# Heads stage: three tiles into PSUM, K and V in one product, four more waits on Pool

**Trace summary.** One profiled execution on the slowest core, in us unless ns is written; L12 is line 12 of the kernel. 1 busy time (PEld: TensorE's weight loads), 2 busy tenths in 40 slices (PEclk: granted clock), 3 DMA queues, 4 the chain that ended last, 5 costly groups with the idle time before them and its releaser, 6 DMA issues. The chain is left out here.

```text
span 5958.9 us, 72732 instructions
## 1 busy us (share of the span) xinstructions
PE 4290.5 (72%) x17616; PEld 2487.5 (42%) x17681; DVE 4362.8 (73%) x7837; ACT 2668.4 (45%) x8447; POOL 3940.6 (66%) x4927
## 2 busy tenths in 40 slices
PE   0577776768888867999655555555788877777776
PEld 0455554534444434666444432221333334444443
DVE  5677777878888869999767656665667766667666
ACT  0566676756666653555433332221223333333333
POOL 1555555668888850000388878887888667777777
PEclk9888888889999988999755555555878777677667
DMA  9333334534434438999643435555556432221120
GB/s 354 110 100 98 100 106 133 145 86 94 94 90 94 90 68 233 286 286 285 169 93 82 93 69 111 108 109 113 139 147 155 123 102 71 70 70 57 57 67 12
DMA packets 755026, 725.11 MB, mean 122 GB/s; under 512 B 520032, under 2 KB 527138, under 8 KB 745520
## 3 DMA queue, kind: packets, MB, share of 16 engines
q1 hardware_dynamic: 464224, 513.22, 30.9%
q0 software_dynamic: 101440, 90.01, 8.4%
q10 hardware_dynamic: 188944, 117.24, 6.4%
HBM read 450.28 MB, written 273.76 MB: 122 GB/s over the span
## 5 line engine op out<-in xcount | busy, mean ns | idle before, releaser
L1442 POOL DMA_INDIRECT df_hs<-u,keep_idx x392 | 400.0, 1021 | 769.0 <-POOLq L250 700.2
L833 POOL DMA_INDIRECT t<-keep_ptr_pay,keep_scat_ptr x392 | 408.4, 1042 | 404.5 <-DVE den_df L690 152.0
L1442 POOL DMA_INDIRECT hd_gat<-u,keep_idx x392 | 472.4, 1205 | 165.2 <-issue 117.7
L2005 POOL DMA_INDIRECT out_x<-hd_x,keep_scat_out x392 | 444.8, 1135 | 131.8 <-issue 119.3
L938 POOL DMA_INDIRECT sc_xg<-t,keep_gather x392 | 425.8, 1086 | 109.5 <-issue 70.4
L1442 POOL DMA_INDIRECT ml_gat<-u,keep_idx x392 | 394.0, 1005 | 98.2 <-issue 68.4
L1442 POOL DMA_INDIRECT pr_gat<-sd,keep_idxsd x392 | 402.3, 1026 | 84.4 <-issue 68.5
L1431 PE MATMUL at_ps_m<-at_vx,keep_msg_twice 128*128 128x512 f32 x784 | 361.4, 604 | 22.7 <-DVE at_vx L1322 22.7
L2149 PE MATMUL hd_ps_h<-keep_weights,hd_xb 128*128 128x128 f32 x784 | 253.1, 424 | 161.3 <-DVE hd_wn L2092 110.1
L710 ACT ACTIVATE den_dh<-den_dc,den_dn_rstd 128x64 f32<-128x64 f32 x1176 | 300.8, 335 | 63.3 <-DVE den_dn_rstd L236 56.4
L2149 PEld LDWEIGHTS hd_ps_h<-keep_weights,hd_xb 128*128 128x128 f32 x784 | 201.3, 315 | 276.1 <-DVE hd_wn L2092 163.9
(11 more groups left out here) (318 smaller groups left out, 13014.3 us busy)
## 6 DMA issues: line engine op xcount, KB each, us to landing
u<-den_dh SPq DMA_DIRECT2D x196, 256.0 KB
t<-tab_row ACTq DMA_DIRECT2D x98, 272.0 KB, 11.2
tab_x<-in_x SPq DMA_DIRECT2D x98, 256.0 KB
den_dx<-in_x SPq DMA_DIRECT2D x98, 256.0 KB
out_x<-den_dx SPq DMA_DIRECT2D x98, 256.0 KB
sc_et<-in_etype_row SPq DMA_DIRECT2D x98, 256.0 KB
at_v<-vt SPq DMA_DIRECT2D x196, 128.0 KB
at_et<-in_etype_row SPq DMA_DIRECT2D x98, 256.0 KB
```

The source lines that it names most:

```text
L833: pool.indirect_dma_start(pairs, bass.IndirectOffsetOnAxis(ap=e.scat_ptr[:, c:c + 1], axis=0), e.ptr_pay[:, c, :], None, bounds_check=NP * ...
L1442: pool.indirect_dma_start(gat[i][:, u, :], None, table, bass.IndirectOffsetOnAxis(ap=idx_all[:, c:c + 1], axis=0), bounds_check=rows - 1, ...
L2005: pool.indirect_dma_start(e.out, bass.IndirectOffsetOnAxis(ap=e.scat_out[:, c:c + 1], axis=0), x4[i][:, u, :], None, bounds_check=NP - 1, ...
```

**Starting point.**

| what | us |
|---|---|
| measured, median of 3 runs (lowest to highest) | 5961.36 (5960.4 to 5969.82) |
| the profiled execution: own time, span of the trace | 5960.71, 5958.9 |
| busy over the whole span: PE, DVE, ACT, POOL | 4290.5, 4362.8, 2668.4, 3940.6 |
| `heads` from 5500 to 5900 us, 400 us: busy PE, DVE, ACT, POOL | 311.89, 274.98, 151.59, 316.02 |
| same stretch: granted TensorE clock, share of the DMA engines | 0.71, 0.18 |
| 5000 to 5900 us, 76 steps: DVE's sum of squares (L189), reciprocal (L199) | 30.0, 13.6 |
| 5000 to 5900 us: PE's product for k (L2172), for v (L2174) | 106.1, 106.8 |

**Reference program.**

```python
q = (feats @ Wq + bq).reshape(n, H, D)          # H = 4 heads, D = 16
k = (feats @ Wk + bk).reshape(n, H, D)
v = (feats @ Wv + bv).reshape(n, H, D)
score = jnp.sum(k[src] * q[dst], axis=-1)
score = jnp.exp(jnp.clip(score / SCALE, -5.0, 5.0))
wv = jax.ops.segment_sum(v[src] * score[..., None], dst, num_segments=n)
z = jax.ops.segment_sum(score, dst, num_segments=n)
wv = wv / (z[..., None] + 1.0)
o = wv.reshape(n, OH) @ Wo + bo
h = feats @ Wf + bf + o
ln = (h - mean(h)) * rsqrt(var(h) + 1e-5) * gamma + beta
return h + ln
```

**Change tried.** The division's reciprocal, its Newton term and the exponentials move from SBUF tiles to PSUM tiles (`inv`, `wz`), one buffer for three. K and V are made by one product with 128 output rows: k below, v above; so z and the weighted values change halves. The row sums of squares of the layer norm are taken by ACT's accumulator (four activations of 64 columns in place of one of 256 and a reduction on DVE), and ACT makes the inverse root itself. Two output products for three are kept in PSUM. Pool, after the gathers of a step, waits for four counters of PE, of groups two to five steps back. Three small copies on DVE at the start lay out the joined weights.

```diff
+                link(v.tensor_copy(e.wkv[:, 0:D], e.W["wk"]))
+                link(v.tensor_copy(e.wkv[:, D:P], e.W["wv"]))
+                link(v.tensor_copy(e.bv_up[D:P, :], e.W["bv"][0:D, :]))
...
-        wz = [s.sb(f"wz{i}", [P, GE]) for i in range(U)]
         wv = [s.sb(f"wv{i}", [P, GE]) for i in range(U)]
-        lnz = s.sb("lnz", [P, GE])
-        rz = s.sb("rz", [P, GE])
-        tz = s.sb("tz", [P, GE])
-        rn = s.sb("rn", [D, GE])
+        lnz = s.sb("lnz", [D, GE])
+        tz = s.sb("tz", [D, GE])
...
-        ps_t, ps_q, ps_k, ps_v, ps_s = s.ps("t", [D, GE]), s.ps("q", [D, GE]), s.ps("k", [D, GE]), s.ps("v", [D, GE]), s.ps("s", [P, GE])
-        ps_h = [s.ps(f"h{i}", [P, TU, 2 * D]) for i in range(U)]
+        ps_t, ps_q, ps_kv, ps_s = s.ps("t", [D, GE]), s.ps("q", [D, GE]), s.ps("kv", [P, GE]), s.ps("s", [P, GE])
+        ps_k, ps_v = ps_kv[0:D, :], ps_kv[D:P, :]
+        wz, inv = s.ps("wz", [P, GE]), s.ps("inv", [P, GE])
+        rz, rn = inv[0:D, :], inv[D:P, :]
+        H = 2
+        ps_h = [s.ps(f"h{i}", [P, TU, 2 * D]) for i in range(H)]
...
                         gather(pool, e.U3, e.idx2, gat, gathered, st.ring(GR), pos(st), EP + NP)
+                        wait(pool, turned, st.n - 1)
+                        wait(pool, kv_ready, st.n - 1)
+                        wait(pool, s_ready, st.n - 2)
+                        wait(pool, h_ready, st.n - 4)
...
-                        v.tensor_tensor(wz[i][0:D, :], vt[i][:, :], wz[i][0:D, :], ALU.mult).then_inc(wz_done, 1)
-                    if b.on():
-                        v.wait_ge(k_ready, b.n + 1)
+                        v.tensor_tensor(wz[D:P, :], vt[i][D:P, :], wz[D:P, :], ALU.mult).then_inc(wz_done, 1)
...
-                        v.tensor_tensor_scan(wv[i][:, ::-1], same[l.s][:, l.cols()][:, ::-1], wz[i][:, ::-1],
+                        v.tensor_tensor_scan(wv[i][:, ::-1], same[l.s][:, l.cols()][:, ::-1], wz[:, ::-1],
...
-                    if g.on():
-                        nrm.sumsq(v, g)
...
-                        nrm.recip(v, ch, g)
-                        ch.put(v.tensor_tensor(f1[:, :, :], ps_h[g.s][:, :, 0:D], nrm.over(nrm.rstd), ALU.mult))
+                        v.wait_ge(nrm.rooted, g.n + 1)
+                        wait(v, x4_done, g.n)
+                        ch.put(v.tensor_tensor(f1[:, :, :], ps_h[g.n % H][:, :, 0:D], nrm.over(nrm.rstd), ALU.mult))
...
-                        v.scalar_tensor_tensor(out=tz[D:P, :], in0=wv[i][D:P, :], scalar=1.0, in1=rz[D:P, :],
+                        v.scalar_tensor_tensor(out=tz[:, :], in0=wv[i][0:D, :], scalar=1.0, in1=rz,
...
-                        v.scalar_tensor_tensor(out=rn[:, :], in0=tz[D:P, :], scalar=-2.0, in1=rz[D:P, :],
+                        v.scalar_tensor_tensor(out=rn, in0=tz[:, :], scalar=-2.0, in1=rz,
...
-                        v.scalar_tensor_tensor(out=wn[i][0:D, :], in0=wv[i][0:D, :], scalar=-1.0, in1=rn[:, :],
+                        v.scalar_tensor_tensor(out=wn[i][0:D, :], in0=wv[i][D:P, :], scalar=-1.0, in1=rn,
...
-                        wait(a, nrm.summed, g.n)
-                        a.activation(nrm.sq[:, :, :], ps_h[g.s][:, :, 0:D], ACT.Square).then_inc(nrm.squared, 1)
+                        for u in range(TU):
+                            m = a.activation(nrm.sq[:, u, :], ps_h[g.n % H][:, u, 0:D], ACT.Square, accum_out=nrm.ss[:, u:u + 1])
+                        m.then_inc(nrm.summed, 1)
...
-                        a.activation(rz[D:P, :], lnz[D:P, :], ACT.Exp, scale=-1.0).then_inc(rz_done, 1)
+                        a.activation(rz, lnz[:, :], ACT.Exp, scale=-1.0).then_inc(rz_done, 1)
...
-                        a.activation(nrm.std[:, :], nrm.std[:, :], ACT.Exp, scale=0.5).then_inc(nrm.rooted, 1)
+                        wait(a, nrm.chain, 2 * g.n - 1)
+                        a.activation(nrm.rstd[:, :], nrm.std[:, :], ACT.Exp, scale=-0.5).then_inc(nrm.rooted, 1)
...
-                        wait(a, wv_done, b.n - (U - 1))
-                        a.activation(wz[b.s][:, :], clip[:, :], ACT.Exp).then_inc(w_done, 1)
-                    if st.on():
-                        a.wait_ge(v_ready, st.n + 1)
+                        wait(a, wv_done, b.n)
+                        a.activation(wz[:, :], clip[:, :], ACT.Exp).then_inc(w_done, 1)
...
-                        wait(pe, x4_done, f.n - (U - 1), e.pe_passed)
+                        wait(pe, x4_done, f.n - (H - 1), e.pe_passed)
...
-                        pe.matmul(ps_k[:, :], e.W["wk"][0:D, :], ht[:, :], start=True, stop=True).then_inc(k_ready, 1)
                         wait(pe, v_kept, st.n, e.pe_passed)
-                        pe.matmul(ps_v[:, :], e.W["wv"][0:D, :], ht[:, :], start=True, stop=True).then_inc(v_ready, 1)
+                        pe.matmul(ps_kv[:, :], e.wkv[0:D, :], ht[:, :], start=True, stop=True).then_inc(kv_ready, 1)
...
```

More of the change, by code:

```diff
@@ L345, in build @@
         e.bq8 = keep.sb("bq8", [P, 1])
+        e.wkv, e.bv_up = keep.sb("wkv", [P, P]), keep.sb("bv_up", [P, 1])
         e.bfo = keep.sb("bfo", [P, D])
@@ L1969, in heads @@
         qt = [s.sb(f"qt{i}", [D, GE]) for i in range(U)]
-        vt = [s.sb(f"vt{i}", [D, GE]) for i in range(U)]
+        vt = [s.sb(f"vt{i}", [P, GE]) for i in range(U)]
         prod = s.sb("prod", [D, GE])
         clip = s.sb("clip", [P, GE])
-        wz = [s.sb(f"wz{i}", [P, GE]) for i in range(U)]
         wv = [s.sb(f"wv{i}", [P, GE]) for i in range(U)]
-        lnz = s.sb("lnz", [P, GE])
-        rz = s.sb("rz", [P, GE])
-        tz = s.sb("tz", [P, GE])
-        rn = s.sb("rn", [D, GE])
+        lnz = s.sb("lnz", [D, GE])
+        tz = s.sb("tz", [D, GE])
         wn = [s.sb(f"wn{i}", [P, GE]) for i in range(U)]
@@ L1981, in heads @@
         x4 = [s.sb(f"x4{i}", [P, TU, D]) for i in range(XO)]
-        ps_t, ps_q, ps_k, ps_v, ps_s = s.ps("t", [D, GE]), s.ps("q", [D, GE]), s.ps("k", [D, GE]), s.ps("v", [D, GE]), s.ps("s", [P, GE])
-        ps_h = [s.ps(f"h{i}", [P, TU, 2 * D]) for i in range(U)]
+        ps_t, ps_q, ps_kv, ps_s = s.ps("t", [D, GE]), s.ps("q", [D, GE]), s.ps("kv", [P, GE]), s.ps("s", [P, GE])
[4 more added lines that the diff above has]
+        ps_h = [s.ps(f"h{i}", [P, TU, 2 * D]) for i in range(H)]
         nrm = s.norm("n", TU)
         gathered, xl_in, same_in, x4_out = s.sems("g", GR), s.sems("xl", 2), s.sems("sa", 2), s.sems("xo", XO)
-        (turned, ht_kept, xb_done, k_ready, q_ready, v_ready, q_kept, v_kept, prod_done, s_ready, clip_done,
+        (turned, ht_kept, xb_done, kv_ready, q_ready, q_kept, v_kept, prod_done, s_ready, clip_done,
          w_done, wz_done, wv_done, lnz_done, rz_done, tz_done, rn_done, wn_done, h_ready, x4_done, lnc, ones_in) = [
-            s.sem(n) for n in ("tu", "htk", "xb", "kr", "qr", "vr", "qk", "vk", "pd", "sr", "cl", "wd",
+            s.sem(n) for n in ("tu", "htk", "xb", "kvr", "qr", "qk", "vk", "pd", "sr", "cl", "wd",
                                "wzd", "wvd", "lz", "rz", "tz", "rn", "wn", "hr", "x4", "ln", "on")]
@@ L2030, in body @@
                     b, c, g = st.back(1), st.back(2), st.back(4)
-                    ch = Chain(v, nrm.chain, g, 3)
+                    ch = Chain(v, nrm.chain, g, 2)
                     if c.on():
@@ L2035, in body @@
                         v.wait_ge(v_kept, c.n + 1)
-                        v.tensor_tensor(wz[i][0:D, :], vt[i][:, :], wz[i][0:D, :], ALU.mult).then_inc(wz_done, 1)
+                        v.tensor_tensor(wz[D:P, :], vt[i][D:P, :], wz[D:P, :], ALU.mult).then_inc(wz_done, 1)
                     if b.on():
-                        v.wait_ge(k_ready, b.n + 1)
+                        v.wait_ge(kv_ready, b.n + 1)
                         v.wait_ge(q_kept, b.n + 1)
                         wait(v, s_ready, b.n)
-                        v.scalar_tensor_tensor(out=prod[:, :], in0=ps_k[:, :], scalar=e.W["bk"][0:D, :], in1=qt[b.s][:, :],
+                        v.scalar_tensor_tensor(out=prod[:, :], in0=ps_k, scalar=e.W["bk"][0:D, :], in1=qt[b.s][:, :],
                                                op0=ALU.add, op1=ALU.mult).then_inc(prod_done, 1)
@@ L2086, in body @@
                         wait(v, x4_out[o.s], 16 * TU * o.k)
-                        v.tensor_tensor(x4[o.s][:, :, :], f1[:, :, :], ps_h[g.s][:, :, D:2 * D], ALU.add).then_inc(x4_done, 1)
+                        v.tensor_tensor(x4[o.s][:, :, :], f1[:, :, :], ps_h[g.n % H][:, :, D:2 * D], ALU.add).then_inc(x4_done, 1)
                         ch.end()
@@ L2103, in body @@
                         a.wait_ge(h_ready, g.n + 1)
-                        wait(a, nrm.summed, g.n)
-                        a.activation(nrm.sq[:, :, :], ps_h[g.s][:, :, 0:D], ACT.Square).then_inc(nrm.squared, 1)
+                        for u in range(TU):
+                            m = a.activation(nrm.sq[:, u, :], ps_h[g.n % H][:, u, 0:D], ACT.Square, accum_out=nrm.ss[:, u:u + 1])
+                        m.then_inc(nrm.summed, 1)
                     if st.on():
```

(18 more changed lines are left out.)

**Forecast.** Pool was taken to bound the stage; 0.8 to 1.1 us less delay a step gives 80 to 105 us over 98 steps, of which 70 us are kept: 5891 us, range 5845 to 5945.

**After the run.** Slower: a run takes 1.7% more time than it did.

The change made the kernel slower: 6071.12 us (median of 8 runs, 6042.8 to 6089.02) against 5967.51 us for the kernel before (8 runs, 5960.4 to 5978.13), a ratio of 1.0172, 95% interval 1.0151 to 1.0193. The profiled execution took 6061.55 us, its span is 6059.8 us. The experiments ran on three chips, on which the kernel before took 5867.65 to 5877.33 us, so they are compared by their ratio to the kernel before on the same chip.

What follows compares the result with a forecast made beforehand.

Steps and rivals of the forecast that it cites:

- DVE's operations on two SBUF tiles hold Pool up, and that PSUM operands end it: Pool's transfers beside DVE's two scans: 1.62 us of delay per step, of which PSUM operands remove 0.8 to 1.1 us.
- Pool bounds the stage and the freed time is kept in good part: In `heads`, Pool's transfers and gaps fill all 900 us; of 80 to 105 us freed, 70 us are kept.
- Pool's four waits end at once and cost little: Pool's new waits before the scatters: nearly implied by the scatters' own wait on x4, so almost free.
- the strongest way to a slower kernel: PSUM operations relieve Pool of nothing, each new wait costs a queue slot, some 0.3 us a step: about 5990 us; slower 0.09.
- the rest of the change gains little: Compute chain gets little shorter: 43.6 us of 900 leave DVE, about 1.4 us a step leaves PE; the order stays.
- PE's clock: PE's clock at 0.71, with PE's waits, takes back a part of the 80 to 105 us, leaving 70 us.

**Why the prediction was wrong.**

**The main cause.** Moving the exponentials and the division's tiles into PSUM made Pool's transfers shorter and the kernel slower. With these two tiles put back into SBUF and all else of the change kept, the kernel took 0.9992 (0.9978 to 1.0007) of the time of the kernel before; with them in PSUM 1.0172 (1.0151 to 1.0193), and 1.0136 (1.0088 to 1.0183) when it was run again, beside a kernel before of 5877.33 us. In the trace the loss is time in which DVE and ACT wait for results that PE had finished by the trace: DVE idles 3.56 us a step before the scan of xb, which needs PE's output product, in place of 1.87, and a step is 12.86 us in place of 11.84. The semaphore that tells DVE of the output product counted 2.86 us after its last matmul in the mean, in place of 0.36 before; with the tiles back in SBUF it was 0.09.

**That DVE's operations on two SBUF tiles hold Pool up, and that PSUM operands end it: right.** A transfer beside the scan of the weighted values took 2.06 us before and 1.01 us after, when that scan read one SBUF and one PSUM tile. The delay taken off Pool was forecast as 0.8 to 1.1 us a step; eight transfers went from 4 x 1.207 + 4 x 1.139 = 9.38 us to 4 x 1.042 + 4 x 1.056 = 8.39 us, 0.99 us. The Trainium skill (SBUF — State Buffer, section "Who interferes with whom") states that a DVE instruction with two SBUF inputs contends with a GpSimd instruction that reads SBUF, and one with at most one SBUF input, outside the two-port modes, does not; by that rule, the traces agree: an added product of two SBUF tiles stretched the transfer beside it to 1.41 us, an added row sum of one left the mean at 1.06 us.

**That Pool bounds the stage and the freed time is kept in good part: wrong.** This is the step that failed. It took the other engines' chain (output product, xb, layer norm, wn) as fixed and a little shorter than Pool's, and kept 70 us of 80 to 105; 104 us were lost. Pool did stop being the bound, but the chain through PE grew: Pool's gaps went from 2.46 to 4.47 us a step, more than the 0.99 us that its transfers saved. The chain grew because PE's results reached their readers late, in one step by 5.8 to 9.0 us. Signs of it stood in the trace before, as 41.6 us of 900 in which DVE waited before xb and the profile found no instruction that ended the wait ("remote"); they became 199.9 us.

**That Pool's issuing without holds and PE's late signals hang together** is supported, and not settled. An unused product of two SBUF tiles on DVE, 0.66 us a step, made the kernel faster, from a ratio of 1.0136 to 1.0172 without it to 1.0041 (1.0023 to 1.0059); a row sum of the same length that reads one tile did not (1.0155, 1.0115 to 1.0195). So it is not DVE's delay that helps. Nor does the traffic into PSUM explain the late signals by itself, as it is the same in every step of the changed kernel: of 40 steps in which Pool had made no pause of over 0.5 us in the 6 us before the output product ended, 33 had its signal over 1 us late, and of 22 with such a pause 1. This is a correlation, since Pool's pauses may themselves follow from late signals. And with the unused product the signal was still 2.12 us late in the mean and 0.4% of the time stayed lost, so a part of the PSUM tiles in it is not excluded. In one late step Pool had already stood idle for 1.9 us when the last signals came, so they did not wait for a transfer that Pool was issuing. What inside the chip keeps PE's signals back is not shown by any run here and stays open.

**That Pool's four waits end at once and cost little: right, but for about 1 us at times.** Added alone to the kernel before they gave 1.0004 (0.9989 to 1.0019), and Pool's gaps stayed at 187.1 us of 900, so they cost no slot of their own. In the kernel after, five of Pool's idle times (43.1 us of 900) ended with the counter of the joined product of k and v, but only 0.4 to 1.1 us behind that of x4, for which the scatters wait anyway; taking all four waits out still left it at 1.0138 (1.0098 to 1.0179). The prediction saw the strongest way to a slower kernel in these waits, with PSUM operations that relieve Pool of nothing. Its price of 5990 us holds one slot of 0.3 us a step; four would have made about 6079 us, near what was measured, but by a mechanism that these runs rule out. The kernel was slower for the opposite reason, because the PSUM operations relieved Pool.

**That the rest of the change gains little: right, and it gained nothing that shows.** The joined K and V, ACT's row sums and the reciprocal that left DVE stand in the kernel with the tiles back in SBUF, which ran at 0.9992 (0.9978 to 1.0007); there Pool's transfers and plain gaps fill the step again.

**PE's clock** was named as what would take a part back. The mean granted clock is lower after (0.66 in place of 0.70, 4900 to 5800 us), but it is not the cause: with the tiles back in SBUF it was 0.62 and nothing was lost; with only the exponentials in PSUM, in the kernel before, it was 0.74 and the ratio 1.0065.

**What to carry to other kernels.**

An engine that is never idle is not proof that shortening its work shortens the step: look at what paces the others, and at waits that the profile puts down to "remote" or to a transfer long past, since a producer that ended microseconds before is a sign that its signal came late, and the times at which the semaphores counted, where the trace has them, can confirm it. Where Pool issues indirect transfers back to back beside a tight loop through PE, try a move that frees Pool in one line first, as here the two tiles, and compare the reader's start with the producer's end before and after. Operations that slow a neighbour down may be doing the rest of the kernel a service; here 0.66 us of useless work a step won back about 1%, though the kernel stayed 0.4% slower than the one before.

**What was not expected of the hardware.**

That signals of PE are seen so late, and in clusters. In one step of the kernel after, the transposes and the head sums ended at 5626.39 and 5627.44, and their readers on ACT and DVE started at 5635.35 and 5635.40; their counters, and that of the product for q, which ended 7.2 us after the head sums, moved at 5635.33, 5635.38 and 5635.42. DVE's and ACT's signals to PE came without such delay in the same step: the product for q began 0.06 us after the scan of xb ended, and the joined product of k and v at 5635.99, 0.06 us after ACT's copy ended. The Trainium skill (TensorE: Matmul & The Clock Gate, section "The cost: per-tile semaphore tail") states that the semaphore counts of several matmuls follow one another, and puts about 26 ns on each. The three counts above stand 42 and 43 ns apart, and there the measurement decides. In a step without the delay the scan of xb started 0.20 us after the output product ended, which leaves room for such a tail; the 5.76 us between the two in the step above is of another kind.
